# Idle products before the first projection, two rotary sums on another engine, and projections one place earlier in an attention and FFN kernel

## The chip, the cores and the metric

The kernel runs on one core of one Trainium2 chip. Its time is the device time of one execution in microseconds (us); for the kernel before, three timed runs gave 897.9, 898.6 and 899.04 us, the median is 898.6. Beside these there is one execution taken with the hardware profiler, from which all rows below come.

Engines by the names of the profile: PE is TensorE (PEld its loading of stationary operands), DVE is VectorE, ACT is ScalarE, POOL is GpSimd, SP is the engine that issues most of the loads. An engine works through its instructions in program order; between engines semaphores count finished work.

## The reference

For x of 2 sequences x 512 tokens x 512 features, all in float32, the kernel computes x + s * g. Here xn is x normalised over its features, s is attention on xn, and g is silu of a feed-forward block on the same xn.

```python
q, k, v = xn @ wq, xn @ wk, xn @ wv      # 32 query heads, 8 k/v heads, 128 wide
q, k = rope(q), rope(k)                  # t1*cos - t2*sin, t1*sin + t2*cos
scores = q k^T * 128**-0.5               # key j is seen by query i if i-128 < j <= i
s = softmax(scores) v @ wo
gate, up, down = (int weight - zero) * scale   # groups of 128 rows
g = silu((silu(xn @ gate) * (xn @ up)) @ down)
out = x + s * g
```

## The kernel before, in words

Every float32 matrix product is done in three passes. Each operand is split into hi (the value rounded to the type in which PE multiplies, made by an ACT copy) and lo (the rest, made by a subtraction on POOL, or on DVE where the source lies in PSUM). `three_passes` (L34 to L38) multiplies hi by lo, lo by hi and hi by hi into one PSUM bank; one projection is 4 x 3 = 12 products of 128x512.

**Units.** Attention goes over 8 k/v heads and, in each, over 2 sequences: 16 units. A unit has six projections: row 0 is k, rows 1 to 4 are the four query heads of this k/v head, row 5 is v; v is then transposed by PE (`turn_v`, counted as row 6). Three PSUM banks take the projections in turn; row k has to wait until row k-3 is drained (`proj_drained`). A unit has four blocks of 128 queries: scores, their maximum (DVE), exponentials (ACT), inversion of the sum (DVE), normalisation (ACT), transposes of the probabilities (PE, `turn_probs`), masking (DVE, `unfold`), hi (ACT) and lo (POOL) of the probabilities, the weighing of v (PE, `weigh_values`), and one block later the output's projection (`project_out`). The next unit's projections are put between these steps: `before(g, b, j)` names the row projected ahead of the weighing in block j, `after` the one behind it, and `left` names the row whose rotation DVE, ACT and POOL do between maximum and inversion. The first head stands ahead of the loop as code of its own, so the first unit can have another order; `first_unit` picks it.

**Rotation.** In all units but the first, `rope` does four DVE operations per row: two half-wide products with sine, one in place in PSUM with cosine, and their sum. ACT then makes hi, POOL lo. In the first unit `rope_first` does three DVE operations and leaves the sum to POOL (`sum_of_roped`), for all five rows.

**Start.** The tokens come in as 8 tiles of 128. The first four (the first sequence) are normalised by DVE (`statistics`, `variance`, `normed`, L940 to L970), transposed by PE (`turn_x`, L663) into four PSUM banks, split into xt_hi by ACT (L788) and xt_lo by DVE (L976). `project_first` (L685 to L691) is the first unit's k; four more projections follow, then the other four token tiles' transposes, then v. Beside this ACT splits ten weight pieces of the first head (`weight_hi`, L527; pieces 0 to 5 are wk, wq and wv, 6 to 9 wo), POOL makes their lo (`weight_lo`, L532). On SP the load of a piece waits until the piece five places earlier is split. After v PE turns v (L609), does the first scores, and the next unit's rows 0 and 1; then comes the loop's body for the first unit.

**End.** Behind the 16 units the feed-forward block runs over 7 pairs of 128-wide slices of its inner size; its first products are already put into the last unit.

Of the kernel before, what the change touches and what calls it, by code (L numbers as in the profile page):

```python
# [12 lines left out]
P = 128  # L13
# [382 lines left out]
def attention_block(nc, sh, fw, x, wq, wk, wv, wo, cos_in, sin_in, causal_in, keep_in, ident_in):  # L396
# [12 lines left out]
    PROJ = 7  # L409
    TURN = 6  # L410
    with ExitStack() as ctx:  # L411
# [28 lines left out]
        var, root, r0, r2, corr, rstd = (sb(name, [P, TT]) for name in ("var", "root", "r0", "r2", "corr", "rstd"))  # L440
        ps = sh.ps
# [25 lines left out]
        proj_drained = sem("proj_drained")  # L467
        v_hi_done = sem("v_hi_done")
# [15 lines left out]
        o_hi_done = sem("o_hi_done")  # L484
        o_split = sem("o_split")
# [61 lines left out]
        def before(g, b, j):  # L547
            return ((2, 3, 5) if first_unit(g, b) else (1, 3, 5))[j]

        def after(g, b, j):  # L550
            return ((None, 4, None) if first_unit(g, b) else (2, 4, None))[j]

        def left(g, b, j):

            return ((1, None, 4) if first_unit(g, b) else (None, 2, 4))[j]
# [40 lines left out]
        def _(pe):  # L596
# [9 lines left out]
            def turn_v(unit, b):  # L606
                pe.wait_ge(proj_drained, unit * PROJ + TURN)
# [85 lines left out]

            pe.wait_ge(ident_ld, 16)
# [6 lines left out]
            turn_v(0, 0)  # L701
            pe.wait_ge(xt_done, TT)
            scores(0, 0, 0, 0)
# [40 lines left out]
        def _(act):  # L744
# [3 lines left out]
            def hi_of_roped(unit, b, i):  # L748
                if isinstance(unit, int) and unit == 0:
                    act.wait_ge(rope_sum, i + 1)  # L750
                else:
                    act.wait_ge(proj_drained, unit * PROJ + (i + 1))
# [54 lines left out]
            for p in range(2):  # L807
                weight_hi(act, 0, p)
            hi_of_x(0)
            for p in range(2, 6):  # L810
# [11 lines left out]
            hi_of_roped(0, 0, 3)  # L822
            hi_of_roped(0, 0, 4)
            act.wait_ge(proj_ready, V_ + 1)
            act.activation(v_t[:, :], bank(0, V_), ACT.Copy).then_inc(proj_drained, 1)
# [6 lines left out]
            for p in range(8, 10):  # L832
                weight_hi(act, 0, p)

            def body(g, last):
                for b in range(2):
# [3 lines left out]
                    for j in range(QB):  # L840
                        n = g * 8 + (4 * b + j)
                        more = ahead or j < QB - 1
                        hi_of_probs(unit, j)
                        if more:
# [32 lines left out]
        def _(pool):  # L877
# [21 lines left out]
            sum_of_roped(1)  # L899
            for i in range(5):  # L900
                lo_of_roped(0, 0, i)
                if i + 2 < 5:
                    sum_of_roped(i + 2)
            pool.wait_ge(turned, TT)
            pool.memset(y[:, TT - 1, :], 0.0).then_inc(y_zeroed, 1)
            for p in range(WO_, WO_ + 2):
                weight_lo(pool, 0, p)
            lo_of_roped(1, 1, 0)
            for p in range(WO_ + 2, NPIECE):
                weight_lo(pool, 0, p)  # L910

            def body(g, last):
                for b in range(2):
# [3 lines left out]
                    for j in range(QB):  # L917
                        lo_of_probs(unit, j)
                        if ahead and j < QB - 1 and left(g, b, j):
# [233 lines left out]
```

## Time and profile before

| what | value |
|---|---|
| timed runs | 897.9, 898.6, 899.04 us; median 898.6 |
| profiled execution | 899.08 us, of which the span is 897.3 us |
| PE, busy share of the span | 98%, 4390 products |
| weight loads of PE | 83% |
| DVE | 72% |
| ACT | 51% |
| POOL | 52% |
| DMA | 61.43 MB, mean 68 GB/s |

A busy share is the time in which an engine has an instruction under way. The ends of products on PE are modelled and overlap the next one's beginning, so for PE the spacing of starts says more than the duration of one. Releasers in brackets tell how long an engine was idle ahead of an instruction and what it waited for.

### The profile page before, as it was taken

What the parts mean: (1) busy time and instruction counts of PE and PEld (TensorE: products, weight loads), DVE (VectorE), ACT (ScalarE), POOL (GpSimd) and SP (SyncE); (2) the same over time, 40 slices, a digit from 0 to 9 for tenths busy, and PEclk for the clock granted to TensorE, in tenths of its full rate; (3) what the DMA queues carried; (4) which work ended last, traced back from release to release, by engine and by line L of the source; (5) the groups of instructions that cost most, each with busy time, mean ns of one, the idle gap of its engine ahead of it and who ended that gap; (6) DMA issues with size and microseconds to landing.
All of it is one profiled execution on the core that took longest, in us unless ns stands there. A gap on an engine that the chain in (4) does not pass through costs nothing. (4 is left out here: it accounts for less than half of the span.)

```text
span 897.3 us, 14391 instructions
## 1 busy us (share of the span) xinstructions
PE 876.4 (98%) x4390; PEld 741.3 (83%) x4390; DVE 644.6 (72%) x1062; ACT 454.3 (51%) x1250; POOL 465.5 (52%) x363
## 2 busy tenths in 40 slices
PE   5989999999999999999999999999999999999997
PEld 4878888888888888888888888888878888888885
DVE  6787777877787877778777787778655657566556
ACT  4666555565656566555656656564652222213223
POOL 4674555555555555555455545654436435435435
PEclk9999999999999999999999999999999999999999
DMA  8021010110101111001101100002316356445452
GB/s 257 3 69 36 24 48 24 36 36 25 45 24 35 26 44 35 23 23 47 35 23 47 35 24 23 23 23 83 89 53 170 100 153 174 118 129 175 118 187 94
DMA packets 84587, 61.43 MB, mean 68 GB/s; under 512 B 3664, under 2 KB 71888, under 8 KB 84560
## 3 DMA queue, kind: packets, MB, share of 16 engines
q1 hardware_dynamic: 83840, 59.98, 23.0%
q10 hardware_dynamic: 720, 1.11, 0.3%
q8 instruction: 14, 0.23, 0.1%
q14 instruction: 13, 0.11, 0.0%
HBM read 58.98 MB, written 2.10 MB: 68 GB/s over the span
## 5 line engine op out<-in xcount | busy, mean ns | idle before, releaser
L36 PE MATMUL ps<-xt_hi,w_lo 128*128 128x512 f32 x604 | 236.9, 392 | 0.7 <-PEq L411 0.5
L37 PE MATMUL ps<-xt_lo,w_hi 128*128 128x512 f32 x604 | 235.7, 390 | 0.0
L38 PE MATMUL ps<-xt_hi,w_hi 128*128 128x512 f32 x604 | 235.2, 389 | 0.0
L881 POOL TENSOR_TENSOR q_lo<-work,q_hi 128x512 fp32r<-128x512 f32 x64 | 82.8, 1295 | 158.8 <-ACT q_hi L753 158.8
L886 POOL TENSOR_TENSOR pt_lo<-kept,pt_hi 128x512 fp32r<-128x512 f32 x112 | 142.8, 1292 | 24.0 <-ACT pt_hi L774 24.0
L38 PEld LDWEIGHTS ps<-xt_hi,w_hi 128*128 128x128 f32 x604 | 113.4, 188 | 23.9
L36 PEld LDWEIGHTS ps<-xt_hi,w_lo 128*128 128x128 f32 x604 | 113.7, 188 | 23.4 <-issue 0.9
L37 PEld LDWEIGHTS ps<-xt_lo,w_hi 128*128 128x128 f32 x604 | 113.7, 188 | 21.2
L763 ACT ACTIVATE probs<-ps,neg_max 128x128 f32<-128x128 f32 x256 | 90.4, 365 | 53.1 <-DVE neg_max L1021 53.1
L774 ACT ACTIVATE pt_hi<-kept 128x512 fp32r<-128x512 f32 x112 | 69.2, 633 | 65.3 <-DVE kept L1031 65.3
L36 PE MATMUL ps<-wo_hi,o_lo 128*128 (+1 forms) x256 | 99.8, 390 | 0.3 <-issue 0.2
L37 PE MATMUL ps<-wo_lo,o_hi 128*128 (+1 forms) x256 | 99.6, 389 | 0.0
L38 PE MATMUL ps<-wo_hi,o_hi 128*128 (+1 forms) x256 | 99.6, 389 | 0.0
L769 ACT ACTIVATE probs<-probs,inv 128x128 f32<-128x128 f32 x256 | 81.5, 389 | 17.3 <-DVE inv L1025 17.3
L189 POOL TENSOR_TENSOR w_lo<-work,w_hi 128x512 fp32r<-128x512 f32 x42 | 56.7, 1355 | 60.6 <-ACT w_hi L184 60.6
L753 ACT ACTIVATE q_hi<-work 128x512 fp32r<-128x512 f32 x64 | 40.5, 632 | 86.6 <-DVE work L1008 84.0
L1031 DVE TENSOR_TENSOR kept<-ps,keep_sb 128x512 f32<-128x512 f32 x112 | 72.6, 684 | 14.9 <-PE ps L628 14.9
L1037 DVE TENSOR_TENSOR o_lo<-ps,o_hi 128x512 fp32r<-128x512 f32 x64 | 44.3, 692 | 50.9 <-ACT o_hi L778 50.9
L334 POOL TENSOR_TENSOR mid_lo<-kept,mid_hi 128x512 fp32r<-128x512 f32 x28 | 43.9, 1570 | 66.9 <-ACT mid_hi L306 66.9
L36 PE MATMUL ps<-k_hi,q_lo 128*128 128x256 f32 (+1 forms) x256 | 76.0, 297 | 0.0
L532 POOL TENSOR_TENSOR w_lo<-work,w_hi 128x512 fp32r<-128x512 f32 x48 | 61.6, 1294 | 23.3 <-ACT w_hi L527 23.3
L38 PE MATMUL ps<-k_hi,q_hi 128*128 128x256 f32 (+1 forms) x256 | 71.6, 280 | 0.0
(96 smaller groups left out, 1728.6 us busy)
## 6 DMA issues: line engine op xcount, KB each, us to landing
work<-L_attn_wq SPq DMA_DIRECT2D x32, 256.0 KB, 2.8
work<-L_attn_wo SPq DMA_DIRECT2D x32, 256.0 KB, 2.6
work<-L_ffn_gate_w SPq DMA_DIRECT2D x14, 256.0 KB, 3.0
work<-L_ffn_gate_z SPq DMA_DIRECT2D x14, 256.0 KB, 4.2
work<-L_ffn_gate_s SPq DMA_DIRECT2D x14, 256.0 KB, 5.3
work<-L_ffn_up_w SPq DMA_DIRECT2D x14, 256.0 KB, 3.2
work<-L_ffn_up_z SPq DMA_DIRECT2D x14, 256.0 KB, 3.9
work<-L_ffn_up_s SPq DMA_DIRECT2D x14, 256.0 KB, 4.7
```

The lines of the kernel that those rows point to most:

```text
L36: pe.matmul(out, stat[1], mov[0], start=first, stop=False)
L37: pe.matmul(out, stat[0], mov[1], start=False, stop=False)
L38: return pe.matmul(out, stat[0], mov[0], start=False, stop=last)
L189: pool.tensor_tensor(lo, self.sh.dq(at % Shared.DQ), hi.bitcast(F32), ALU.subtract).then_inc(self.sh.w_split, 1)
L532: pool.tensor_tensor(lo, raw[p % RING][:, :], hi.bitcast(F32), ALU.subtract).then_inc(w_split, 1)
L763: act.activation(probs[:, h, :], ps_score[:, h, 1, :], ACT.Exp, bias=neg_max[:, h:h + 1], accum_out=total[:, h:h + 1]).then_inc(exp_done, 1)
L769: act.activation(probs[:, h, :], probs[:, h, :], ACT.Copy, scale=inv[:, h:h + 1]).then_inc(probs_ready, 1)
L774: act.activation(pt_hi[:, w, :], kept[:, w, :], ACT.Copy).then_inc(pt_hi_done, 1)
L881: pool.tensor_tensor(lo, row_of(unit, b, i), hi.bitcast(F32), ALU.subtract).then_inc(rope_split, 1)
L886: pool.tensor_tensor(pt_lo[:, w, :], kept[:, w, :], pt_hi[:, w, :].bitcast(F32), ALU.subtract).then_inc(pt_split, 1)
L1031: dve.tensor_tensor(kept[:, w, :].rearrange("p (h c) -> p h c", h=GQ), ps_pt.rearrange("p (h c) -> p h c", h=GQ), keep[:, w, :].unsqueeze( ...
L1037: dve.tensor_tensor(o_lo[:, j % 2, :, :], ps_o.rearrange("p (h c) -> p h c", h=GQ), o_hi[:, j % 2, :, :].bitcast(F32), ALU.subtract).then_ ...
```

## The change

Five edits, all of which act in the first unit:

1. DVE sets one 128x512 tile (row 0 of the second unit's q_hi, unused until then) to 1.0 as its first instruction; PE multiplies it by its own first 128 columns 24 times into the last PSUM bank, before it waits for the first token tile. Nobody reads the result.
2. Rows 3 and 4 of the first unit's rotation go through `rope` (four DVE operations, the sum included) instead of `rope_first` and POOL's sum. POOL's order is now sum 0, lo 0, sums 1 and 2, lo 1 to 4.
3. ACT copies v out of PSUM ahead of the hi part of row 4; a semaphore of its own (`v_drained`) lets PE turn v. The first scores wait for six instead of eight xt_lo tiles; the next unit's row 0 waits for all eight.
4. In the first unit the order of the next unit's projections is: block 0 rows 2 and 3, block 1 row 4, block 2 v (before: block 0 row 2, block 1 rows 3 and 4, block 2 v). The rotations go along: row 3 into the left place and row 4 into the before place of block 1.
5. ACT splits weight piece 1 behind the four xt_hi copies instead of ahead of them. The wo pieces 8 and 9 (ACT and POOL) and the lo part of the next unit's row 0 (POOL) stand behind the probabilities' hi and lo of block 0.

```diff
@@ the waits and the order of the first unit
-            return ((2, 3, 5) if first_unit(g, b) else (1, 3, 5))[j]        # before
+            return ((2, 4, 5) if first_unit(g, b) else (1, 3, 5))[j]
-            return ((None, 4, None) if first_unit(g, b) else (2, 4, None))[j]  # after
+            return ((3, None, None) if first_unit(g, b) else (2, 4, None))[j]
-            return ((1, None, 4) if first_unit(g, b) else (None, 2, 4))[j]  # left
+            return ((1, 3, None) if first_unit(g, b) else (None, 2, 4))[j]
@@ turn_v, PE
-                pe.wait_ge(proj_drained, unit * PROJ + TURN)
+                if isinstance(unit, int) and unit == 0:
+                    pe.wait_ge(v_drained, 1)
+                else:
+                    pe.wait_ge(proj_drained, unit * PROJ + TURN)
@@ PE, the start
+            pe.wait_ge(idle_in, 1)
+            for _i in range(IDLE_PRODUCTS):      # 24; idle = q_hi[:, 1, 0, :]
+                pe.matmul(ps[:, TT - 1, :], idle[:, 0:P], idle, start=True, stop=True)
             pe.wait_ge(ident_ld, 16)
             turn_x(0)
...
             turn_v(0, 0)
+            pe.wait_ge(xt_done, GROUP + 2)
+            scores(0, 0, 0, 0)
             pe.wait_ge(xt_done, TT)
-            scores(0, 0, 0, 0)
             project(0, 1, 1, 0)
@@ ACT
-                if isinstance(unit, int) and unit == 0:
+                if isinstance(unit, int) and unit == 0 and i < SUMMED:      # 3
                     act.wait_ge(rope_sum, i + 1)
...
-            for p in range(2):
-                weight_hi(act, 0, p)
+            weight_hi(act, 0, 0)
             hi_of_x(0)
-            for p in range(2, 6):
+            for p in range(1, 6):
                 weight_hi(act, 0, p)
...
             hi_of_roped(0, 0, 3)
+            act.wait_ge(proj_ready, V_ + 1)
+            act.activation(v_t[:, :], bank(0, V_), ACT.Copy).then_inc(v_drained, 1)
             hi_of_roped(0, 0, 4)
-            act.wait_ge(proj_ready, V_ + 1)
-            act.activation(v_t[:, :], bank(0, V_), ACT.Copy).then_inc(proj_drained, 1)
             hi_of_v(0, 0)
...
-            for p in range(8, 10):
-                weight_hi(act, 0, p)
...
                         hi_of_probs(unit, j)
+                        if first_unit(g, b) and j == 0:
+                            for p in range(8, 10):
+                                weight_hi(act, 0, p)
@@ POOL
             sum_of_roped(0)
-            sum_of_roped(1)
             for i in range(5):
                 lo_of_roped(0, 0, i)
-                if i + 2 < 5:
-                    sum_of_roped(i + 2)
+                if i == 0:
+                    sum_of_roped(1)
+                    sum_of_roped(2)
...
-            lo_of_roped(1, 1, 0)
-            for p in range(WO_ + 2, NPIECE):
-                weight_lo(pool, 0, p)
...
                         lo_of_probs(unit, j)
+                        if first_unit(g, b) and j == 0:
+                            lo_of_roped(1, 1, 0)
+                            for p in range(WO_ + 2, NPIECE):
+                                weight_lo(pool, 0, p)
@@ DVE
+            dve.memset(idle.bitcast(F32), 1.0).then_inc(idle_in, 1)
             statistics(range(0, GROUP))
...
             normed(1)
-            for i in range(1, 5):
+            for i in range(1, SUMMED):
                 rope_first(i)
+            for i in range(SUMMED, 5):
+                rope(0, 0, i)
             lo_of_x(1)
```

`rope` takes its row by `row_of` (in the first unit four buffers in turn, else two) and counts its cosine products from row 3 of the first unit on; `lo_of_v` counts `proj_drained` up by two in the first unit, in place of the copy of v, so that the next unit's row 1 waits for it.

## Rows read from the trace of the kernel before

**Rows 1.** The page's first part, PE and PEld: busy us (share of the span), instructions.

```profile
PE 876.4 (98%) x4390; PEld 741.3 (83%) x4390; DVE 644.6 (72%) x1062; ACT 454.3 (51%) x1250; POOL 465.5 (52%) x363
```

**Rows 2.** PE's waits, whole span: who waited for whom, us, times, longest.

```profile
PE ps L36 <- POOL pt_lo L886: 2.7, 1, 2.7
```

**Rows 3.** Timeline, PE, 8 to 20 us: start, duration, engine, line, operation, [idle before].

```profile
9.04 3.65 PE L663 MATMUL ps<-ident_sb,y 128*128 128x128 f32 x16 [9.04 <-DVE y L970]
13.38 2.07 PE L685 MATMUL ps<-xt_hi,w_hi 128*128 128x512 f32 x4 [0.69 <-ACT xt_hi L788]
15.25 1.91 PE L688 MATMUL ps<-xt_hi,w_lo 128*128 128x512 f32 x4
16.95 1.69 PE L691 MATMUL ps<-xt_lo,w_hi 128*128 128x512 f32 x4
18.48 0.40 PE L36 MATMUL ps<-xt_hi,w_lo 128*128 128x512 f32 x1
```

**Rows 4.** Timeline, PE, 29 to 75 us.

```profile
29.41 1.91 PE L663 MATMUL ps<-ident_sb,y 128*128 128x128 f32 x16
...
35.05 0.66 PE L609 MATMUL ps<-ident_sb,v_t 128*128 128x128 f32 x4 [0.98 <-ACT v_t L825]
...
46.72 0.39 PE L38 MATMUL ps<-xt_hi,w_hi 128*128 128x512 f32 x1
49.76 0.47 PE L36 MATMUL ps<-pt_hi,v_lo 128*128 128x512 f32 x1 [2.66 <-POOL pt_lo L886]
...
50.88 0.36 PE L36 MATMUL ps<-k_hi,q_lo 128*128 128x256 f32 x1
...
62.31 0.36 PE L36 MATMUL ps<-k_hi,q_lo 128*128 128x256 f32 x1
```

**Rows 5.** Timeline, POOL, 0 to 75 us.

```profile
0.25 0.10 POOL L1144 MEMSET const-float32-0.0<- 128x1 f32 x1 [0.25 <-issue]
...
14.64 5.03 POOL L532 TENSOR_TENSOR w_lo<-work,w_hi 128x512 fp32r<-128x512 f32 x4 [1.79 <-ACT w_hi L527]
```

**Rows 6.** Timeline, DVE, 0 to 75 us.

```profile
8.35 1.91 DVE L970 TENSOR_SCALAR y<-y,mv,rstd 128x512 f32<-128x512 f32 x4
...
16.74 0.45 DVE L948 TENSOR_SCALAR var<-mv 128x4 f32<-128x4 f32 x1
18.76 0.69 DVE L993 TENSOR_TENSOR work<-ps,tables 64x512 f32<-64x512 f32 x1 [1.56 <-PE ps L691]
...
20.80 0.17 DVE L955 RECIPROCAL r<-root 128x4 f32<-128x4 f32 x1
...
21.20 1.15 DVE L959 TENSOR_TENSOR corr<-r,var 128x4 f32<-128x4 f32 x1
...
22.78 0.69 DVE L993 TENSOR_TENSOR work<-ps,tables 64x512 f32<-64x512 f32 x1
...
31.66 2.47 DVE L976 TENSOR_TENSOR xt_lo<-ps,xt_hi 128x512 fp32r<-128x512 f32 x4
...
37.04 0.69 DVE L1019 TENSOR_TENSOR ps<-ps,causal_sb 128x512 f32<-128x512 f32 x1
...
55.42 0.69 DVE L1021 TENSOR_REDUCE neg_max<-ps 128x4 f32<-128x512 f32 x1
...
57.89 0.69 DVE L1003 TENSOR_TENSOR work<-ps,tables 64x512 f32<-64x512 f32 x1
...
60.07 0.69 DVE L1008 TENSOR_TENSOR work<-ps,work 128x512 f32<-128x512 f32 x1
```

**Rows 7.** Timeline, ACT, 0 to 75 us.

```profile
13.93 0.63 ACT L527 ACTIVATE w_hi<-work 128x512 fp32r<-128x512 f32 x1 [0.61 <-DMA work<-L_attn_wq]
...
30.05 2.07 ACT L788 ACTIVATE xt_hi<-ps 128x512 fp32r<-128x512 f32 x4 [0.53 <-PE ps L663]
...
34.41 0.58 ACT L825 ACTIVATE v_t<-ps 128x512 f32<-128x512 f32 x1
...
57.90 1.28 ACT L769 ACTIVATE probs<-probs,inv 128x128 f32<-128x128 f32 x4 [0.25 <-DVE inv L1025]
```

More of the change, by code:

```diff
@@ L409, in attention_block @@
     PROJ = 7
+    SUMMED = 3
     TURN = 6
@@ L440, in attention_block @@
         var, root, r0, r2, corr, rstd = (sb(name, [P, TT]) for name in ("var", "root", "r0", "r2", "corr", "rstd"))
+        idle = q_hi[:, 1, 0, :]
+        IDLE_PRODUCTS = 24
         ps = sh.ps
@@ L467, in attention_block @@
         proj_drained = sem("proj_drained")
+        v_drained = sem("v_drained")
         v_hi_done = sem("v_hi_done")
@@ L484, in attention_block @@
         o_hi_done = sem("o_hi_done")
+        idle_in = sem("idle_in")
         o_split = sem("o_split")
@@ L985, in lo_of_v @@
                 dve.tensor_tensor(v_lo[:, b, :, :], bank(b, TURN).rearrange("p (t c) -> p t c", t=QB),
-                                  v_hi[:, b, :, :].bitcast(F32), ALU.subtract).then_inc(proj_drained, 1)
+                                  v_hi[:, b, :, :].bitcast(F32),
+                                  ALU.subtract).then_inc(proj_drained, 2 if isinstance(unit, int) and unit == 0 else 1)
             def rope_first(i):
@@ L998, in rope @@
             def rope(unit, b, i):
-                par, half, at = (5 * b + i) % 2, P // 2, bank(b, i)
+                half, at, to = P // 2, bank(b, i), row_of(unit, b, i)
+                rows = 4 if isinstance(unit, int) and unit == 0 else 2
                 dve.wait_ge(proj_ready, unit * PROJ + (i + 1))
-                wait(dve, rope_split, unit * 5 + (i - 1))
-                dve.tensor_tensor(roped[0:half, par, :], at[half:P, :], sin[half:P, :], ALU.mult).then_inc(sin_done, 1)
-                dve.tensor_tensor(roped[half:P, par, :], at[0:half, :], sin[0:half, :], ALU.mult).then_inc(sin_done, 1)
+                wait(dve, rope_split, unit * 5 + (i + 1 - rows))
+                dve.tensor_tensor(to[0:half, :], at[half:P, :], sin[half:P, :], ALU.mult).then_inc(sin_done, 1)
+                dve.tensor_tensor(to[half:P, :], at[0:half, :], sin[0:half, :], ALU.mult).then_inc(sin_done, 1)
                 dve.wait_ge(sin_done, unit * 10 + (2 * i + 2))
                 dve.tensor_tensor(at, at, cos[:, :], ALU.mult).then_inc(cos_done, 1)
-                dve.wait_ge(cos_done, unit * 5 + (i - 4))
-                dve.tensor_tensor(roped[:, par, :], at, roped[:, par, :], ALU.add).then_inc(proj_drained, 1)
+                dve.wait_ge(cos_done, unit * 5 + (i + 1 - SUMMED))
+                dve.tensor_tensor(to, at, to, ALU.add).then_inc(proj_drained, 1)
             def fold_and_max(n, j):
```

## The prediction

> **What bounds the kernel now.** I read the page's first part, then TensorE's (PE's) list of waits, then the timelines of PE, VectorE (DVE), ScalarE (ACT) and GpSimd (POOL) over the first 75 us. The page has PE busy 876.4 of 897.3 us [rows 1]. The waits name few gaps, all early: PE waits 2.7 us for pt_lo [rows 2], begins only at 9.04 us, when the first normalised token tile is there [rows 3], and stands 0.98 us ahead of the turning of v [rows 4]; from 60 to 200 us the list names none. The edits all lie in front of this stretch without waits, so what is won or lost by then moves the whole rest, and the end with it.
>
> A second early loss is no gap. The four products of L688 start 15.25 to 16.95, 0.425 us apart: 512 columns at 1.2 GHz. From 18.48 on, a four-projection stretch takes 10.93 us to 29.41, 48 products 0.228 us apart: the 2.4 GHz level [rows 3, 4]. (The granted-clock column reads 1.00 here throughout; the spacing decides.) Ahead of the rise PE did 3.65 us of transposes, a gap of 0.69 and then 512-column products from 13.38 on.
>
> The sum is made against the profiled run's own 899.08 us (span 897.3 and 1.8 around it); it is 0.5 above the median of the three timed runs, 898.6.
>
> **Part 1: idle products (24 of 128x512) and the start.** They need only the memset on DVE, which has nothing else to do before tokens come. The first engine work is at 0.25 [rows 5]; a memset of 128x512 costs at most a 0.69 us DVE pass over that shape [rows 6], at least nothing; so PE starts at 0.3 to 1.2; I take 1.2. When does the clock rise? After before's real products began it took 18.48-13.38 = 5.1 us; counted from the first transpose, 18.48-9.04 = 9.4 [rows 3]. I take 5.1, as these are products of the same form as the nearest row's. Then 12 products run 0.425 us apart to 6.3, the other 12 at 0.228 to 9.05: just where the first tile is ready anyway (9.04), so the products cost nothing. If they were over sooner, PE would wait for the tile.
>
> Transposes at the higher clock: 16 took 1.91 us at 29.41 [rows 4], 0.48 a tile, the pace at which DVE delivers (four tiles in 1.91) [rows 6]. So ACT's first xt_hi begins at 9.05 + 0.48 + 0.2 for the hand-over = 9.73 (the split of weight piece 1 now stands behind the four). Four copies go at 2.07/4 = 0.52 [rows 7]: the last ends at 9.73 + 3x0.52 + 0.6 = 11.9. K's projection starts at 11.95 instead of 13.38. It takes 12x0.228 = 2.74 instead of 5.10: the next one starts at 14.69 instead of 18.48, 3.8 us sooner. Its weight is in time: piece 1's hi 11.9 to 12.5, POOL's lo 1.26 more (5.03/4) [rows 5], 13.8. Pieces 2 to 5 stay, since they wait for their loads (13.93) [rows 7].
>
> **Part 2: two rotary sums on DVE, v copied sooner, up to the first scores** (row 0 is k, rows 1 to 4 the query heads, row 5 v). From 18.48 to the end of V's projection (35.05 - 0.98 = 34.07) PE ran without a wait: 15.59 us [rows 3, 4]. If that holds, V ends at 14.69 + 15.59 = 30.28. Does DVE keep up? It is through with the second group's statistics where before was, 1.2 us sooner, about 16.0 (before it then waited for K's projection until 18.76). Rotation 0 takes 2.04 (18.76 to 20.80): 18.1. The five small operations of the second normalisation took 20.80 to 22.78, 1.98: 20.1. Rotations 1 and 2 are three operations each, 0.73 apart (57.89 to 60.07): 24.4. Rotations 3 and 4, now four operations on DVE, 2.87 each (57.89 to 60.07 + 0.69): 30.15 [rows 6]. The two sums thus cost DVE 2x0.7 and take two 1.26 us passes and their hand-overs off POOL. ACT's split of row 4 isn't due until v is copied (0.58), at 30.33 + 0.58 = 30.91 [rows 7], so DVE has 0.75 us of slack. The new wait on V's projection stands on ACT ahead of that split, v's split and the first exponentials; the first of them comes 0.58 later by it. Row 4's split 0.63 (an ACT pass over 128x512) to 31.54, POOL 1.26 to 32.86, then the last head's share of the scores, about 0.5 by estimate (a quarter of the 1.99 us from 35.05 to 37.04): 33.4. The other three heads are done by then: POOL now makes sums 1 and 2 ahead of row 1's lo, but from 19.7 on has only three sums and four splits of 1.26 to do by 31 (8.8 us, ACT's hi parts in between). And the wait on six instead of eight xt_lo tiles is met: 30.15 + 0.62 + 0.69 = 31.5 (pace 2.47/4) against v turned at 31.4. The first fold, at 37.04 before [rows 6], starts at 33.4: **3.64 us won.** v copied in the old place would have been 0.6 later, behind row 4's split; the price is 0.4 on the last head, so this edit is worth some 0.2.
>
> What speaks against DVE keeping up is the second normalisation. Of its five operations one, 128x4 wide, took 1.15 us where the first took 0.17, and the 128x4 variance 0.45, both while POOL ran [rows 5, 6]. After the change these five stand at 18.1 to 20.1, with POOL's weight splits until 19.67 and its first rotary sum behind them. Bounds: 1.0 us (the first two of them took 0.2 each, 20.80 to 21.20, so five undisturbed take 1.0) and 3.1 (each until POOL's current pass ends). At 1.0 nothing changes, at 3.1 DVE's slack is used up and xt_lo and row 4 come 0.4 to 0.8 late: 2.9 us won instead of 3.64. I take the row's 1.98.
>
> **Part 3: the next unit's projections one place earlier.** From the first fold up to the scores of query block 2 (50.88 before [rows 4]) DVE's order is unchanged, and DVE's, ACT's chain (fold, exponentials, rotations 0, 1, 2 of the next unit, unfold) sets the normalised probabilities, 50.5 before; so all that shifts by 3.64 and no more. In this stretch PE waited from 46.95 (46.72 + 0.23) to 49.76, 2.81 us, for pt_lo, which stood on POOL behind a k_lo split and two wo_lo pieces (3x1.26), and on ACT behind two wo_hi pieces. Both are now behind it: pt_lo is there at 45.9 on before's axis, ahead of 46.95. So the projection of row 3 (2.73 us) fits into the old gap, and PE is at the same point at 50.88 with one projection more done. That is the gain; but the next block now lacks it. There PE has scores, row 4's projection, the output's projection, the weighing: 62.31-50.88 = 11.43 before, 8.7 now, while DVE must fit row 3's rotation (2.87) between the maximum (55.42 + 0.69 = 56.11 [rows 6]) and the inversion: 59.0, inversion 0.2, row 3's hi 0.5, four normalisations 1.28 [rows 7], last turning 0.33: the scores of block 3 start at 61.3 instead of 62.31. PE idles 1.7 us, and of 2.73 only **1.0 us is won.** Block 2 lost a rotation on DVE, so nothing more is late: the output split that PE waits for ends at 64.0, 4 us ahead of its use.
>
> No DMA is added. The four wo loads of the first head wait on weight splits on SP; the second split comes 1 us later, and the pieces aren't used before 38 us.
>
> Sum: 3.64 + 1.0 = 4.65 us. 899.08 - 4.65 = 894.4; from the median 893.95. I take **894.2**, between the two.
>
> **Rivals.** *Late clock.* If the rise takes 9.4 us as from the first transpose, the products end at 11.05, the first tile waits 2.0 us for PE: 2.65 won, 896.2. The same size results if the level falls again while PE only transposes, between 9.05 and 11.95: K's projection takes 5.1 again. Against the fall: 2.81 us of no work at 46.95 did not lower it, products stood 0.23 apart behind it. For it: before's transposes did not end in a rise.
> *Normalisation blocked throughout.* Of the five operations three read two tiles in SBUF, and POOL has a pass ready at every moment from 14.64 to the end of its first sum. If each waits for a pass to end, the 3.1 us bound holds: 2.9 + 1.0 = 3.9 won, 894.9 by the mean of the two bases. For it: the 1.15 us row. Against it: two of the three ran at 0.2 us just then. The Trainium skill (SBUF — State Buffer, "Who interferes with whom") says that a DVE instruction with two SBUF inputs and a GpSimd one that reads SBUF shut each other out for a whole instruction, whichever starts first; the 1.15 us row agrees.
> *Slower: the idle products hold PE and don't lift the clock.* 24x0.425 = 10.2 to 11.4, slow transposes 3.65, gap 0.69: K's projection starts at 15.7, V ends at 36.4, the first fold at 39.5, 2.5 late; less 1.0: 1.5 us slower, 900.3. It decides against the change from the point where the products end past 9.9 with the lower level still on in K's projection. Against it: the same form of product did lift the level in 5.1 us.
> *The first unit becomes DVE's.* Two more sums on DVE and blocked small operations: each us by which rotation 4 ends after 30.9 is one lost. To leave under 1.8 us of gain it would have to end after 33.7, past the worst bound (31.2); or POOL's reordered sums hold back row 1. Then some 897.5.
>
> **Numbers.** Forecast 0.53 (893.4 to 894.7), normalisation blocked 0.20, late clock 0.12, first unit DVE's 0.05, slower rival 0.06, more than forecast (a shorter stall in block 2) 0.04. The 8-in-10 range is 892.9 to 896.6: it takes in the blocked normalisation and the late clock. A measurement of this kernel can tell 0.2%, 1.8 us: faster 0.89, same 0.05, slower 0.06.
>
> **What would show it.** Products 0.425 apart, then 0.228, done near 9; K's projection from 12.0, twelve products 0.23 apart; V over near 30.3; first fold near 33.4; no wait on pt_lo in block 0 and a new one, near 1.7 us, of PE's turning on normalised probabilities in block 2; no wait after that; same spacing of products past 75 us. Wrong if K's projection shows 0.42 us spacing, if the first tile's transposes start after 10, or if rotation 4 ends after 31.5.

## The result, and the profile after

The kernel after takes 896.08 us, median of its twelve timed runs (eleven lie from 895.29 to 896.47; one, at 2301.43, was disturbed, and without it the median is 896.04), against 898.82 for the kernel before (12 runs, 897.72 to 900.11): a ratio of 0.9969 without the disturbed run, 95% interval 0.9960 to 0.9978. 2.74 us are won where 4.65 were forecast. The time lies in the 8-in-10 range, but above the 893.4 to 894.7 that the forecast itself had; its likeliest value, 894.2, lies 1.9 us below the time. Of the rivals' times the late clock's, 896.2, is nearest, and that is chance: the clock was not late.

The profiled execution of after took 895.29 us (span 893.5), 3.79 less than the profiled one of before, and was the fastest of after's runs. Its timeline of PE (columns as in [rows 3]):

```profile
1.47 8.00 PE L707 MATMUL ps<-q_hi 128*128 128x512 f32 x24 [1.47 <-DVE q_hi L1073]
9.31 1.91 PE L673 MATMUL ps<-ident_sb,y 128*128 128x128 f32 x16
12.06 1.20 PE L695 MATMUL ps<-xt_hi,w_hi 128*128 128x512 f32 x4 [0.84 <-ACT xt_hi L804]
...
14.92 0.39 PE L36 MATMUL ps<-xt_hi,w_lo 128*128 128x512 f32 x1
...
30.20 0.39 PE L38 MATMUL ps<-xt_hi,w_hi 128*128 128x512 f32 x1
31.27 0.66 PE L619 MATMUL ps<-ident_sb,v_t 128*128 128x128 f32 x4 [0.69 <-ACT v_t L839]
32.18 0.33 PE L36 MATMUL ps<-k_hi,q_lo 128*128 128x128 f32 x1 [0.26 <-DVE xt_lo L993]
...
43.71 0.39 PE L36 MATMUL ps<-pt_hi,v_lo 128*128 128x512 f32 x1
...
47.47 0.35 PE L36 MATMUL ps<-k_hi,q_lo 128*128 128x256 f32 x1
...
55.58 0.39 PE L38 MATMUL ps<-pt_hi,v_hi 128*128 128x512 f32 x1
56.79 1.20 PE L638 MATMUL ps<-ident_sb,probs 128*128 128x128 f32 x4 [0.83 <-ACT probs L785]
57.77 0.35 PE L36 MATMUL ps<-k_hi,q_lo 128*128 128x256 f32 x1
```

Read it beside [rows 3, 4]. Within the 24 idle products the starts stand 0.43 us apart up to 6.33 and 0.23 apart from there on: that is where the clock rose to its 2.4 GHz level. The sixteen transposes of the first token tiles take 1.91 us where they took 3.65; K's projection begins at 12.06 (13.38 before) and is over in 2.86 us (5.10), so the next projection starts at 14.92 instead of 18.48. The scores of query block 2 (47.47) come 3.41 us sooner than in before, those of block 3 (57.77) 4.54 sooner. The weighing at 43.71 has no bracket: the 2.66 us wait for pt_lo is gone. In its place stands one on the normalised probabilities of block 2: the engine is idle from 55.81 (55.58 + 0.23) to 56.79, and as the four normalised pieces come one by one, the four turnings then take 0.98 (56.79 to 57.77) instead of 0.36 (61.95 to 62.31 in before). The list of PE's waits (engine, line, waited for: us, times, longest) has nothing else of size:

```profile
PE ps L707 <- DVE q_hi L1073: 1.5, 1, 1.5
PE ps L695 <- ACT xt_hi L804: 0.8, 1, 0.8
PE ps L638 <- ACT probs L785: 0.8, 1, 0.8
PE ps L619 <- ACT v_t L839: 0.7, 1, 0.7
```

DVE's timeline shows what became of the small operations of the second normalisation and of the two sums; the first two rows are the first group's, with POOL idle:

```profile
7.04 0.17 DVE L965 TENSOR_SCALAR var<-mv 128x4 f32<-128x4 f32 x1
...
7.89 0.16 DVE L976 TENSOR_TENSOR corr<-r,var 128x4 f32<-128x4 f32 x1
...
15.76 0.89 DVE L965 TENSOR_SCALAR var<-mv 128x4 f32<-128x4 f32 x1
...
19.18 1.22 DVE L976 TENSOR_TENSOR corr<-r,var 128x4 f32<-128x4 f32 x1
...
30.24 0.69 DVE L1028 TENSOR_TENSOR work<-ps,work 128x512 f32<-128x512 f32 x1
30.85 2.47 DVE L993 TENSOR_TENSOR xt_lo<-ps,xt_hi 128x512 fp32r<-128x512 f32 x4
...
33.84 0.69 DVE L1039 TENSOR_TENSOR ps<-ps,causal_sb 128x512 f32<-128x512 f32 x1
```

And POOL's, in the same stretch; the second row, from a narrower window, is the second of the four passes that the first row merges:

```profile
14.06 5.07 POOL L539 TENSOR_TENSOR w_lo<-work,w_hi 128x512 fp32r<-128x512 f32 x4 [0.17 <-ACT w_hi L534]
15.32 1.30 POOL L539 TENSOR_TENSOR w_lo<-work,w_hi 128x512 fp32r<-128x512 f32 x1
19.08 1.30 POOL L908 TENSOR_TENSOR work<-work 128x512 f32<-128x512 f32 x1
...
31.81 1.28 POOL L897 TENSOR_TENSOR q_lo<-work,q_hi 128x512 fp32r<-128x512 f32 x1 [0.76 <-ACT q_hi L769]
```

The operation at 19.18, 128x4 wide, ends at 20.40, with POOL's pass (19.08 + 1.30 = 20.38); the variance (0.45 in [rows 6]) now takes 0.89 and ends at 16.65, with the pass that ends at 15.32 + 1.30 = 16.62. With POOL idle the same two operations took 0.16 and 0.17. The last sum, the one of L1028, ends at 30.93, and the first fold starts at 33.84 instead of 37.04: 3.20 us won.

**What is won by 60 us isn't kept.** Two pairs of the same instructions, first from before:

```profile
64.05 0.40 PE L37 MATMUL ps<-xt_lo,w_hi 128*128 128x512 f32 x1
...
153.07 0.39 PE L38 MATMUL ps<-xt_hi,w_hi 128*128 128x512 f32 x1
...
155.34 0.39 PE L36 MATMUL ps<-wo_hi,o_lo 128*128 x1
...
598.39 0.36 PE L36 MATMUL ps<-k_hi,q_lo 128*128 128x256 f32 x1
```

and from after:

```profile
59.50 0.40 PE L37 MATMUL ps<-xt_lo,w_hi 128*128 128x512 f32 x1
...
148.64 0.40 PE L38 MATMUL ps<-xt_hi,w_hi 128*128 128x512 f32 x1
...
150.95 0.39 PE L36 MATMUL ps<-wo_hi,o_lo 128*128 x1
...
594.58 0.36 PE L36 MATMUL ps<-k_hi,q_lo 128*128 128x256 f32 x1
```

The lead is 4.55 us at 64 and 3.81 at 598. It goes in fourteen steps of 0.05, one in each unit, 40 us apart and always at the same products of a unit. Such a step is the projection above: the ten products from 153.07 to 155.34 take 2.27 us in before and 2.31 in after (148.64 to 150.95). No wait stands beside it in either list. What the other engines do there doesn't differ either: DVE's fold starts 0.48 behind the projection's first product in both kernels, POOL's split 0.70, and the next DMA packets come only some 1.5 us behind it. Behind the attention nothing more is lost (3.79 at PE's last product).

The sum closes: 4.55 us won by 64 us, less 0.76 given back in the loop, makes 3.79 between the two profiled executions. After's was 0.79 below its median and before's 0.26 above its own: 3.79 - 0.79 - 0.26 = 2.74.

### The profile page after: what moved, and what is told of

Read it like the earlier page. It is cut to its first block and busy times, and to the rows that moved or that the text cites. A ratio compares the mean times of both kernels' runs of the same rounds, so it can differ in the third digit from the quotient of the medians.

```text
span 893.5 us, 14415 instructions
## 1 busy us (share of the span) xinstructions
PE 881.9 (99%) x4414; PEld 744.2 (83%) x4414; DVE 645.7 (72%) x1065; ACT 453.9 (51%) x1250; POOL 463.4 (52%) x361
## 3 DMA queue, kind: packets, MB, share of 16 engines
q10 hardware_dynamic: 720, 1.11, 0.4%
## 5 line engine op out<-in xcount | busy, mean ns | idle before, releaser
L37 PE MATMUL ps<-k_lo,q_hi 128*128 128x256 f32 (+1 forms) x256 | 71.7, 280 | 0.0
```

Of the source, the lines that this page charges most:

```text
L37: pe.matmul(out, stat[0], mov[1], start=False, stop=False)
```

## The experiments

Twelve kernels ran, in three groups of four, each group on one chip with runs of before beside it (medians of before 899.3, 899.12 and 898.75). "Lead" is how much sooner a PE product starts than the same product of before, counted from the last one, in the profiled execution. "Store" is the median time of the two last output stores from issue to landing.

| run | first fold | lead at 64 us | lead at the end | store | median us | ratio, 95% interval |
|---|---|---|---|---|---|---|
| before | 37.04 | - | - | 2.5 | - | - |
| after | 33.84 | 4.55 | 3.79 | 2.5 | 896.08 | 0.9969, 0.9960 to 0.9978 |
| e1 after, no idle products | 37.06 | 1.24 | 0.51 | 2.0 | 897.70 | 0.9976, 0.9966 to 0.9985 |
| e2 idle products alone | 35.71 | 1.31 | 1.32 | 2.0 | 898.71 | 0.9996, 0.9987 to 1.0005 |
| e3 no idle products, sums on POOL | 37.43 | 0.89 | 0.10 | 2.0 | 897.91 | 0.9985, 0.9976 to 0.9994 |
| e4 after, sums on POOL | 35.87 | 1.24 | 0.46 | 2.0 | 897.84 | 0.9986, 0.9976 to 0.9995 |
| e5 e4 and idle products in its waits | 35.95 | 2.35 | 1.60 | 2.0 | 896.74 | 0.9968, 0.9955 to 0.9980 |
| e6 after again | 33.98 | 4.39 | 3.59 | 2.5 | 895.70 | 0.9962, 0.9949 to 0.9976 |
| e7 order tables alone | 35.94 | 1.10 | 1.11 | 2.5 | 898.84 | 1.0003, 0.9992 to 1.0014 |
| e8 after, small operations in PSUM | 34.23 | 4.08 | 3.27 | 2.0 | 894.58 | 0.9949, 0.9935 to 0.9962 |
| e9 e8, row 4 split ahead of v | 32.92 | 5.45 | 4.69 | 2.0 | 893.80 | 0.9946, 0.9933 to 0.9960 |
| e10 idle products and v's copy | 36.22 | -0.18 | -0.18 | 2.0 | 898.50 | 0.9997, 0.9986 to 1.0007 |
| e11 moved pieces alone | 35.44 | 1.75 | 1.75 | 2.5 | 898.86 | 1.0007, 0.9998 to 1.0016 |
| e12 e9, 18 idle products and 3 | 33.05 | 5.30 | 4.53 | 2.0 | 893.79 | 0.9944, 0.9931 to 0.9958 |

Two columns have to be read ahead of the rest. **The store** is a difference behind PE's last product that no edit aimed at. The page's lines on DMA issues (out<-in, engine, count, KB each, median us from issue to landing), over the last 4.5 us of after:

```profile
out<-res SPq DMA_DIRECT2D x2, 128.0 KB, 2.5
```

and of e8:

```profile
out<-res SPq DMA_DIRECT2D x2, 128.0 KB, 2.0
```

In before, after, e6, e7 and e11 the last few packets of the final store come singly, spread over 0.7 us, and the span ends 6.7 us behind the start of PE's last product; in the other nine it ends 5.9 behind it. What differs is a load of instructions. While after's last store is on its way (890.42 to 893.10), the list of DMA queues has beside the store's own packets

```profile
q14 instruction: 1, 0.01, 0.9%
```

one packet of 8 KB; it took 0.40 us, and the store's late packets come behind it. In all five of these profiles such a packet begins 0.84 to 0.88 us behind the last store's issue; in the other nine it comes 1.17 us or more ahead of that issue, or after the landing. That agrees in fourteen profiles of fourteen, but no edit tested it. So up to 0.75 us of a ratio in this table can come from the last store and not from the edit. After and e6, the same program, agree, so it may well belong to the program; only profiled executions show it. Before and after both have the longer store, so their difference is free of it. Edits are judged by the leads first.

**The lead's loss** of 0.73 to 0.81 us between 64 us and the end is there in all nine kernels that have the order tables, v's early copy and the moved pieces together, with idle products or without, with sums on either engine. It is absent with the tables alone (e7), the pieces alone (e11), the idle products alone (e2) and these with v's copy (e10). So it comes with a pair or all of the three edits to the order, though the loop in which it arises is written the same in all. The steps are the same 0.05 per unit in all nine, on three chips, so it is no chance of an execution. Which pair it is, and by what, no run tells.

**e1: idle products taken out of after.**

```diff
-            pe.wait_ge(idle_in, 1)
-            for _i in range(IDLE_PRODUCTS):
-                pe.matmul(ps[:, TT - 1, :], idle[:, 0:P], idle, start=True, stop=True)
...
-            dve.memset(idle.bitcast(F32), 1.0).then_inc(idle_in, 1)
```

> The changed kernel without its memset and its 24 idle products. By the prediction's own working the clock then rises as late as before: K's projection runs again in about 4.9 us from about 13.3 us, the first fold comes at about 36.7 to 36.9, and only the order of the projections is left: 1.0 to 1.4 us won, ratio 0.9985 to 0.9990. The rival that the order and the moved sums alone carry the gain expects 2.7 us or more, ratio 0.997. On the 0.75 us that the changed kernel loses evenly between 64 and 600 us: if it comes from 48 more instructions ahead of PE's loop, it is absent here; if it comes from the other places of POOL's and ACT's work in the first unit, it is here.

Its transposes took 3.65 us again, K's projection began at 13.41, the first fold at 37.06: in the profiled execution, what after had won up to the fold came only with the idle products. The lead at 64 us is 1.24, against 4.55, and lies within the 1.0 to 1.4 expected. The medians are 1.6 us apart, with intervals of the ratios that overlap. The ten times fall in two groups, four at 895.77 to 895.89 and six at 897.58 to 898.10: some executions are 2 us faster without any idle product, for which e7 shows a likely reason.

**e2: idle products alone, on the kernel before.** The memset and the 24 products are added, nothing else.

> The kernel before with the memset and the 24 idle products alone. By the prediction's working K's projection ends at about 14.9 us, V's at 30.6, the first fold comes at 33.7 to 34.2 (POOL's five sums and five splits, 12.6 us from 19.7 on, end at 32.5 or later), and the 2.7 us wait for pt_lo stays: 2.9 to 3.3 us won by 62 us, ratio of the times 0.9965 to 0.997 if nothing is lost later. The rival that idle products only shift the wait expects under 1 us. The even loss between 64 and 600 us: 0.7 us here if it comes from the added PE instructions, none if it comes from the order.

The next projection starts at 15.22, 3.26 us sooner than in before, but the first fold at 35.71, only 1.33 sooner, where 33.7 to 34.2 were expected. PE's waits over the first 100 us:

```profile
PE ps L36 <- POOL pt_lo L892: 2.6, 1, 2.6
PE ps L612 <- ACT v_t L831: 2.5, 1, 2.5
```

The wait ahead of the turning of v, 0.98 in [rows 4], has grown to 2.5: ACT copies v behind row 4's split, which waits for a sum on POOL. What the clock gave, POOL's queue kept. And 1.31 us of lead are its best case: of its four runs with a mean granted clock of 0.998 or 0.999 three took 896.99 to 897.2 and one 898.81, and the seven at 0.996 or 0.997 took 898.2 to 900.6. Alone the edit isn't to be told from no change.

**e10: e2 with v copied ahead of row 4's split** (the copy with its own semaphore, and the first scores waiting for six xt_lo tiles).

> The kernel before with the 24 idle products and v copied ahead of row 4 (and the scores' wait on six tiles), with the sums on POOL and the old order. Theory that POOL's sums then hold the scores' heads: PE's 2.5 us wait ahead of v's turning shrinks to 0.7, about 1.3 us of waits for the third and fourth head come instead, the first fold is at 35.0 to 35.8 as with the products alone (35.71); the 2.6 us wait for pt_lo stays; 0 to 0.5 us faster than the products alone (898.7), with falls of the clock in some executions: 897.5 to 898.7, ratio 0.9985 to 1.0. Rival that v's place alone held the products' gain back: 896.5 or less, ratio 0.997. The even loss from 64 to 600 us is here if it comes from v's copy and its semaphore.

The wait for v falls to 0.7, but two of 0.6 to 0.7 for q_lo follow, ahead of the third and the fourth head's share of the scores, and behind them the granted clock fell, from 35.13 to 38.54: the stall has moved, and cost the clock as well. The lead falls from 0.82 at the fold to -0.18 at 64 us, though the wait on pt_lo is shorter (1.5). No gain.

**e7 and e11: the two halves of the projections' move.** e7 takes over the three order tables (`before`, `after`, `left`), e11 the moved pieces of wo with row 0's lo part behind block 0's probabilities.

> The kernel before with the three order tables of the first unit alone (rows 2, 3 in block 0, row 4 in block 1); weight pieces, v's copy, sums as before, no idle products. The wait for pt_lo stays behind POOL's wo pieces but row 3 no longer stands in block 1: the 2.7 us wait stays and a second one in block 2 comes with it, so 1.5 to 1.8 us slower, ratio 1.0018. The rival that the tables carry the gain by themselves expects 1 us faster. The even loss of 0.75 us from 64 to 600 us: here if it comes from the order of PE's projections; absent if it comes from the other edits.

> The kernel before with the wo pieces 8 and 9 and the lo part of the next unit's row 0 behind the probabilities of block 0, nothing else. By the prediction's working of part 3 the wait for pt_lo goes, but no product stands ready to use it: PE waits 2 to 2.7 us for the normalised probabilities of block 1 instead, and nothing is won: ratio 0.9995 to 1.0005. Rival that the pieces' place alone removes the stall: 2.5 us won, ratio 0.997. The even loss from 64 to 600 us is here if it comes from these pieces' place.

Tables alone keep the wait on pt_lo (2.7 us); pieces alone lose it, and PE then stands in the next place, on block 1's probabilities (first 100 us of e11):

```profile
PE ps L628 <- ACT probs L769: 1.9, 1, 1.9
```

Neither is faster; the second stall that I expected in e7, and with it the loss of 1.5 us, did not come. In after, with both, there is one projection more to fill the gap and the wait left is 0.83, one block later. What the move is worth can be read off the table, as the lead at 64 us less the gain at the first fold: 1.26 to 1.35 us in eight of the nine kernels that have the whole move, with idle products or without (the ninth is e4, where the clock fell in this stretch), against 0.00 in e7 and 0.15 in e11. The leads of e7 and e11 come from somewhere else, which e7's timeline of PE shows:

```profile
9.14 3.65 PE L663 MATMUL ps<-ident_sb,y 128*128 128x128 f32 x16 [9.14 <-DVE y L970]
13.47 1.20 PE L685 MATMUL ps<-xt_hi,w_hi 128*128 128x512 f32 x4 [0.69 <-ACT xt_hi L788]
14.51 1.07 PE L688 MATMUL ps<-xt_hi,w_lo 128*128 128x512 f32 x4
```

Here there are no idle products, the same slow transposes, the same gap of 0.69 as in [rows 3], and yet K's products stand 0.23 us apart from the second group on at the latest, the 2.4 GHz level; in before they stood 0.425 apart until 18.48. So the same front part can be followed by either level. Of the five profiles without idle products two (e7, e11) had the higher level in K's projection; of the nine with them all nine did, its products 0.23 us apart from the second one on. What they buy is that the rise no longer hangs on chance, as far as these profiles show.

**e3 and e4: the sums left on POOL**, in after without and with its idle products.

```diff
-    SUMMED = 3
+    SUMMED = 5
...
+            sum_of_roped(1)
             for i in range(5):
                 lo_of_roped(0, 0, i)
-                if i == 0:
-                    sum_of_roped(1)
-                    sum_of_roped(2)
+                if i + 2 < 5:
+                    sum_of_roped(i + 2)
```

> The changed kernel without idle products and with all five rotary sums on POOL as before: what is left is v copied sooner, the projections one place earlier and the moved weight pieces. By the working: the first fold at 36.8 to 37.0, no wait on pt_lo in block 0, a new wait of 1.5 to 1.7 us at the turning of block 2, 1.0 to 1.2 us won, ratio 0.9987 to 0.9989. The rival that the stall is only moved one block on expects no gain, ratio 1.000.

> The changed kernel with all five rotary sums on POOL as before. By the working POOL's last split then ends near 33 us instead of 33.1, DVE is free 1.4 us sooner, and the first fold moves by under 0.4 us either way: ratio within 0.0005 of the changed kernel's 0.997. The rival that the two sums on DVE hold back the scores by xt_lo and the split of row 4 expects the first fold 0.5 us or more ahead of the changed kernel's 33.84; the opposite rival, that POOL is the bound, expects it 0.5 us or more behind.

Without idle products the place of the sums is worth little (leads 0.89 and 1.24, e3 and e1). With them it is worth 3.3 us of the 4.55, and the forecast of no difference failed: of the two rivals, the one with POOL as the bound came. Part of this is POOL's: the last head's products, which wait for its q_lo, begin at 34.92 in e4 and at 33.24 in after, and the first fold starts at 35.87. (E4's clock also rose late, and K's projection began at 12.65. That is not it: in e5 K's projection began at 12.00, and the fold came no sooner.) The rest is the clock. E4's stretches of 2 us around the scores (start:end, length, then busy time and count of PE, PEld, DVE, ACT and POOL, the granted clock, DMA share, GB/s):

```profile
32.00:34.00 2.00, 1.39 (x13) 1.25 (x12) 0.70 (x2) 1.12 (x2) 2.00 (x3) 1.00 0.00 0
34.00:36.00 2.00, 1.32 (x7) 1.18 (x6) 0.49 (x3) 0.00 (x0) 1.33 (x2) 0.73 0.02 4
36.00:38.00 2.00, 2.00 (x6) 1.52 (x6) 1.26 (x2) 0.67 (x4) 0.00 (x0) 0.50 0.00 0
38.00:40.00 2.00, 2.00 (x10) 1.62 (x9) 0.29 (x2) 1.75 (x10) 0.00 (x0) 0.92 0.01 4
```

The granted clock reads 0.50 at 36 to 38, the 1.2 GHz level. PE had been doing 128-column products with two waits between heads, and in the timeline:

```profile
33.70 0.33 PE L36 MATMUL ps<-k_hi,q_lo 128*128 128x128 f32 x1 [0.61 <-POOL q_lo L897]
...
34.92 0.47 PE L36 MATMUL ps<-k_hi,q_lo 128*128 128x128 f32 x1 [0.68 <-POOL q_lo L897]
...
37.01 0.63 PE L36 MATMUL ps<-xt_hi,w_lo 128*128 128x512 f32 x1
37.43 0.63 PE L37 MATMUL ps<-xt_lo,w_hi 128*128 128x512 f32 x1
```

the 512-column products behind them stand 0.42 apart. The nine products from 34.92 on took 3.37 us (to 38.29); the same nine took 1.77 in after (33.24 to 35.01).

**e5: e4, with idle products in these waits**: three ahead of the turning of v, two each ahead of the third and fourth heads, into a bank not yet in use.

> The kernel with five sums on POOL again (e4), in which the granted clock fell to half from 34.9 to 38.3 us, with seven more idle products in PE's waits there: three ahead of v's turning, two each ahead of the third and fourth head of the first scores. Theory that the fall of the clock is what e4 loses against the changed kernel: no fall in the profile, the first fold by 34.9 us, all runs like e4's undisturbed ones, median 896.2 to 896.9, ratio 0.997. Rival that POOL's later splits alone cost e4 the 1.8 us: the median stays at 897.5 to 898, ratio 0.9985.

The clock doesn't fall any more, and the lead at 64 us rises from 1.24 to 2.35, although the first fold comes no sooner: the fall had cost at least 1.1 us. The runs agree: of e4's eleven, the two with a mean granted clock of 1.0 took 896.24 and 896.85, the others 897.54 to 898.43, and e5's seven took 896.11 to 896.83. What stays between e5 and after, 2.20, is POOL's lateness, 2.11 at the fold. The fold came at 35.95 where I had expected 34.9: POOL's chain of a sum and a split for each row, whose last split ended at 35.30, and not PE's waits, sets it.

**e6 and e8: after once more, and after with the second group's small results in PSUM.** In e8 variance, square and correction of the second group are written to a free corner of PSUM, so that of the inputs of each at most one lies in SBUF (one reciprocal more, written to both).

```diff
-                dve.tensor_tensor(corr[:, c], r2[:, c], var[:, c], ALU.mult).then_inc(newton, 1)
+                dve.tensor_tensor(co, r2[:, c], v_, ALU.mult).then_inc(newton, 1)
```

> The changed kernel itself once more, on the chip of the other runs of this call. Theory that its runs differ by when the clock rises under the idle products: another rise time than 6.3 us, the products' end moves by 0.47 of the difference, K's projection with it, the rest as before; median 895.9 to 896.4, no fall of the clock. Rival that the first profiled execution was a chance of another kind: the same rise with another time.

> The changed kernel with the second group's variance and normalisation kept in PSUM, so that none of these small operations of DVE reads or writes two tiles in SBUF (one reciprocal more). Theory that POOL's passes block them: the variance takes 0.2 us instead of 0.89, the third small operation 0.2 instead of 1.22, rotation 1 starts 1.3 to 1.6 us sooner, near 19.3; rotation 4 ends near 29.4, and the first fold comes 0.2 to 0.5 us sooner, since POOL's split of row 4 is then last; ratio 0.9965. Rival that these operations are slow in themselves: the same 0.9 and 1.2 us, first fold unchanged at 33.8.

In e6 the clock rose sooner than in after, between 5.47 and 5.83, and the products were over sooner, as expected; but the first tile was turned only from 9.34 on and K's projection began at 12.12, no sooner than in after (12.06). The lead is 4.39 for 4.55. A rise sooner than after's thus won nothing; a later one costs, as in e4 and e8, where the clock rose at 7.6 and K's projection began at 12.65 and 12.67.

e8's DVE:

```profile
16.37 0.17 DVE L970 TENSOR_SCALAR ps<-mv 128x4 f32<-128x4 f32 x1
...
19.08 0.17 DVE L984 TENSOR_TENSOR ps<-r,ps 128x4 f32<-128x4 f32 x1
```

Both ran at 0.17 us in the middle of POOL's four splits (14.69 to 19.75 in e8), where after's took 0.89 and 1.22. That is the blocking, shown by taking it away; that PSUM is merely the quicker place is ruled out by the first group's rows in after, which took 0.17 and 0.16 in SBUF with POOL idle. The Trainium skill (SBUF — State Buffer, "Who interferes with whom") has DVE and GpSimd share a pair of SBUF ports that one instruction holds to its end; a DVE instruction with two SBUF inputs contends there with a GpSimd instruction that reads SBUF, and a tensor_scalar in a two-port mode does too. The two long rows of after and the two short ones of e8 agree.

What it was worth is less than the medians say (894.58 against 895.70). In e8 the last sum ends at 29.76, 1.17 us sooner than in after, but the first fold starts only 0.30 sooner than in e6, counted from the start of K's projection (34.23 - 12.67 = 21.56 against 33.98 - 12.12 = 21.86). The scores now wait for POOL's q_lo of the last head. Some 0.8 us of the medians' difference fit what stands behind PE's last product, the store (6.74 and 5.94 us from its start to the end of the span).

**e9: e8 with row 4 split ahead of v's copy**, since its sum is now there in time.

```diff
+            hi_of_roped(0, 0, 4)
             act.wait_ge(proj_ready, V_ + 1)
             act.activation(v_t[:, :], bank(0, V_), ACT.Copy).then_inc(v_drained, 1)
-            hi_of_roped(0, 0, 4)
```

> The kernel with the small operations in PSUM (e8), and ACT's split of row 4 back ahead of the copy of v. In e8 rotation 4 ended at 29.76 us and ACT then stood idle until v's projection ended at 31.1, so the split costs nothing there: POOL's split of row 4 ends about 1.2 us sooner, the wait of 0.3 us for it goes, the first fold comes 0.3 to 0.5 us sooner; 0.2 to 0.5 us faster than e8, ratio 0.9945. Rival that v's copy ahead is needed in any case: 0.3 us or more slower than e8.

The wait for q_lo goes, and the first fold starts at 32.92, 21.08 behind K's start: another 0.48. The lead at 64 us, 5.45, is the largest of all. The median, 0.8 below e8's, moved a little more than the 0.2 to 0.5 expected, on another chip. Copying v ahead of row 4's split, as the change does, was the wrong way round as soon as DVE came in time.

**e12: e9 with 18 idle products ahead and 3 in PE's wait behind the transposes.**

> e9 with 18 idle products ahead of the tokens and three in PE's 0.84 us wait ahead of K's projection. Theory that the products' length costs time only where the clock rises late: the first tile's transposes start at 9.05 to 9.2 whatever the rise (with 24 they started at 9.3 to 9.9), 0.2 to 0.5 us faster than e9 in the median, K's projection at 2.4 GHz from 11.9 to 12.2. Rival that fewer products let the clock fall or rise late: K's projection 0.42 us apart, 1 us or more slower than e9.

The transposes began at 9.12, as expected, but the 0.2 to 0.5 us did not come: the median is e9's, 893.79. The five runs lie within 0.2 us (893.73 to 893.93; e9's within 0.83), which with five runs each is no more than a hint. What six products fewer can save is seen in e4 and e8: there the 24 lasted until 10.07, and the transposes began at 9.9 instead of 9.06 to 9.34. E9 and e12 are the best versions: 5 us below before, 2.3 below after's median; of each some 0.75 may be the store.

## Why the forecast came out too low

By the steps of the prediction, on the profiled executions:

- **Idle products and the clock.** Forecast: start 1.2, rise near 6.3, products over at 9.05, K's projection from 11.95, next one at 14.69. Found: 1.47, 6.3, over at about 9.3, 12.06, 14.92. The mechanism held, and the rise is that of products, not of transposes: the late clock rival did not come. That the rise came at 6.3 was luck, though. In the nine profiles with idle products it came from 4.3 (e5) to 7.6 (e4, e8), with PE's start at 1.47 in all. The start was 0.27 late (the memset began only at 0.93), and that ran on to V's end, 30.59 against 30.28.
- **v, row 4 and the first fold.** Forecast 33.4, found 33.84. (The terms of that step, 31.54 + 1.26 + 0.5, make 33.3; 33.4 has 0.1 more in it.) Row 4's lo part was there at 33.09 instead of 32.86, as v was copied 0.3 later; from there to the fold I had put 0.54, and where PE really waits for that part it takes 0.65 (e8: 33.58 to 34.23). In after PE didn't wait for it: the first scores had waited 0.26 for an xt_lo tile, and the last head came to its products only at 33.24. 0.23, 0.11 and the remaining 0.10 make the 0.44.
- **Normalisation.** I took 1.98 us for five operations from a partly blocked row, and the variance ahead of them at the 0.45 of before. The five took 2.07 (18.73 to 20.80), the variance 0.89. So rotation 4 ended at 30.93, not 30.15, at the edge of the slack I gave it (30.9): only about 0.1 of it reached the fold. The blocked rival was right in its mechanism, as e8 shows; its 3.1 us did not come, as of the three operations with two SBUF inputs one met a whole pass of POOL, one the last 0.2 us of a pass, and one none. My argument against it, that two of the three ran at 0.2 us "just then", was misread from the rows of before: POOL's sum ran from 21.03 to 22.33 there, and the two started at 21.01 and 22.59, ahead of it and behind it.
- **Projections one place earlier.** Forecast: pt_lo's wait gone, a new stall of 1.7 us on block 2's probabilities, 1.0 us won. Found: the wait gone, and 10.30 us from block 2's scores to block 3's where 8.70 without a stall were left, so a stall of 1.60 in the forecast's terms and 1.13 won there. Another 0.21 was won ahead of block 2: I had taken DVE's and ACT's chain for the bound and let all move with the fold (3.20 sooner), but PE turned block 1's probabilities without a wait in both kernels, and its scores came 3.41 sooner. Together 1.34 (4.54 - 3.20). The term was too pessimistic by 0.34, and hid most of the 0.44 above: at 62 us the lead was 4.54 for 4.65.
- **"What is won or lost by then moves the whole rest, and the end with it."** This step failed. 0.76 us of the lead went in the loop, in products spaced a few ns further with no wait in any list; why is open. I had read "no waits" as "nothing can change", and nothing in before's profile speaks of it.
- **From one execution to the median.** 894.4 was made against one profiled execution, and after's profiled one, 895.29, is the fastest of its runs. The median lies 0.79 higher. What differs in the others isn't shown; a rise as late as in e4 and e8, with K's projection 0.6 later, would be of that size.

Of the 1.9 us by which 894.2 is too low, 0.76 is thus the loss in the loop, 0.79 the execution, 0.11 the terms, and the rest that I took a value between two bases.

One thing I got right for an incomplete reason. I priced the two sums on DVE as 0.7 us each, with two passes less on POOL; e4 shows that they are worth 3.3 us, because without that the last head is late and the clock falls behind PE's waits in the scores. My slower rival had the clock fail at K's projection; the place where it does fail, in kernels next to this one, is the scores.

## What to carry to other kernels

Here lifting the clock paid only once the engines that feed PE were sped up with it: the idle products alone, the order tables alone and the moved pieces alone each came out at a ratio of 0.9996 to 1.0007, all of them together, with the two sums on DVE and v's early copy, at 0.997. After such a change look at who is last at the next meeting point, and look again after each repair: DVE's small operations, then v's copy ahead of row 4, were worth a further 0.8 us at the first fold here (e9 against e6, counted from K's start). And judge a change of a few us by where it should act (the lead at a fixed product), not only by the median, since up to 0.75 us of these medians can come from the last store.

## What the runs showed of the hardware

- **The clock's rise is not repeatable.** After the same 3.65 us of transposes and a 0.69 us gap, K's products ran 0.425 us apart in before, e1 and e3 and 0.23 apart in e7 and e11. Behind idle products that all began at 1.47 it came at 4.3 to 7.6. E1's two groups of times, 2 us apart, are likely the same thing, but its faster group has no profile.
- **It fell behind short waits.** In e4, 128-column products with waits of 0.61 and 0.68 us were followed by the 1.2 GHz level from 34.91 to 38.32, while the single 2.66 us wait of [rows 4] was not followed by any. With seven idle products there (e5) the level stayed.
- **A 128x4 operation on DVE can take 1.22 us** beside a pass of POOL, with whose end it ended; 0.16 with POOL idle, and 0.17 beside POOL with one input in PSUM.
- **An even loss without a wait**, 0.05 us once a unit, 0.76 in all, the same in nine kernels: open.
- **The last 128 KB stores take 2.5 or 2.0 us** to land: 2.5 in the five profiles in which a packet of instructions falls into the last one, 2.0 in the nine in which it doesn't.
